# Mixer's output product in three passes of high and low parts, the second unit's product moved into the next pair's step

**Profiler page.** The page is one execution under the profiler, slowest core; times in us unless marked ns, Lnnn a source line. Parts: engine busy times, 40 slices in busy tenths (PEclk is TensorE's granted clock), DMA queues, the critical chain, the costliest instruction groups (busy, mean ns, idle before and its releaser), DMA issues. The chain is left out here.

```text
span 945.8 us, 18405 instructions
## 1 busy us (share of the span) xinstructions
PE 817.4 (86%) x5355; PEld 678.5 (72%) x5360; DVE 702.6 (74%) x1295; ACT 630.8 (67%) x1082; POOL 292.4 (31%) x292
## 2 busy tenths in 40 slices
PE   4847687858958489999999999999999999998695
PEld 3744475757845478888888888888888888887584
DVE  4997955886465368787888888788787887886744
ACT  2743751746624568788787888868788787885472
POOL 2441001435643212222222222322222222222474
PEclk9988868979977679999999999999999999999798
DMA  6002651000010322222222222222222222210001
GB/s 216 0 3 73 90 71 67 0 1 1 0 45 0 81 68 89 75 87 73 84 88 75 89 78 90 74 81 87 77 87 72 84 86 76 88 62 32 1 0 44
DMA packets 72131, 59.05 MB, mean 62 GB/s; under 512 B 37600, under 2 KB 53728, under 8 KB 71968
## 3 DMA queue, kind: packets, MB, share of 16 engines
q1 hardware_dynamic: 70732, 57.08, 20.5%
q10 hardware_dynamic: 1364, 1.53, 0.6%
HBM read 54.13 MB, written 4.46 MB: 62 GB/s over the span
## 5 line engine op out<-in xcount | busy, mean ns | idle before, releaser
L1699 DVE SCALAR_TENSOR_TENSOR arena<-ps,arena 128x511 f32<-128x511 f32 (+2 forms) x192 | 143.9, 749 | 83.9 <-ACT arena L1510 68.4
L1656 POOL TENSOR_TENSOR arena<-arena 128x512 f32<-128x512 f32 x64 | 81.7, 1276 | 216.5 <-DVE arena L1707 203.8
L1638 POOL TENSOR_TENSOR HL<-arena,HH 128x512 fp32r<-128x512 f32 x64 | 69.9, 1093 | 192.5 <-DVE arena L1707 170.7
L1435 PE MATMUL ps<-arena 128*128 128x256 f32 x512 | 127.4, 391 | 0.6 <-DVE arena L1749 0.6
L1378 PE MATMUL ps<-XH,HH 128*128 128x512 f32 x256 | 114.8, 448 | 3.6 <-POOL HL L1638 3.6
L1516 ACT ACTIVATE arena<-ps 128x512 f32<-128x512 f32 x128 | 76.0, 594 | 54.1 <-PE ps L1399 54.1
L1435 PEld LDWEIGHTS ps<-arena 128*128 128x128 f32 x512 | 91.6, 188 | 22.9 <-DVE arena L1749 6.8
L429 PE MATMUL ps<-XH,ring 128*128 128x512 f32 x224 | 89.9, 401 | 14.5 <-DVE arena L525 10.6
L1378 PE MATMUL ps<-XL,HH 128*128 128x512 f32 x256 | 102.2, 399 | 0.0
L1378 PE MATMUL ps<-XH,HL 128*128 128x512 f32 x256 | 101.8, 398 | 0.0
L1416 PE MATMUL ps<-arena 128*128 128x128 f32 x768 | 96.1, 275 | 1.4 <-DVE arena L1728 1.4
(11 more groups left out here) (219 smaller groups left out, 1806.5 us busy)
## 6 DMA issues: line engine op xcount, KB each, us to landing
arena<-in_w_zx SPq DMA_DIRECT2D x64, 256.0 KB, 2.8
arena<-cs_rows SPq DMA_DIRECT2D x64, 256.0 KB
arena<-in_w_out SPq DMA_DIRECT2D x64, 128.0 KB, 9.1
W<-in_w SPq DMA_DIRECT2D x1, 2304.0 KB, 10.4
arena<-in_w_gu SPq DMA_DIRECT2D x1, 1536.0 KB, 15.4
feature_rows<-arena SPq DMA_DIRECT2D x8, 192.0 KB, 2.6
arena<-feature_rows SPq DMA_DIRECT2D x24, 64.0 KB, 3.1
X<-in_x SPq DMA_DIRECT2D x1, 1024.0 KB, 5.8
```

Source lines behind the costliest of these rows:

```text
L1435: mm = pe.matmul(ps[:, BO0 + c // 2, (c % 2) * DIM:(c % 2 + 1) * DIM], YG[:, u % 2, c * P:(c + 1) * P], WOS[:, u % 2, :], start=False, sto ...
L1638: pool.tensor_tensor(WL[:, u % 2, :, :], WZX[:, u % 2, :, :], WH[:, u % 2, :, :].bitcast(fp32), ALU.subtract).then_inc(sem("m_wl"), 1)
L1656: pool.tensor_tensor(YA[:, back, :], YA[:, back, :], YQ[:, u % 2, :], ALU.add).then_inc(sem("m_ya"), 1)
L1699: dve.scalar_tensor_tensor(CV[:, u, s:SEQ], ps[:, BX, 0:SEQ - s], CVP[:, ds(t.tile(front, u), 1), TAPS - 1 - s:TAPS - s].squeeze(1), CV[:, ...
```

**Starting point.**

| what | value |
|---|---|
| time, median of 3 runs | 950.01 us (948.43 to 950.02) |
| the profiled execution: time, span | 947.57 us, 945.8 us |
| TensorE busy over the span | 817.4 us (86%) |
| VectorE, ScalarE, GpSimd busy over the span | 702.6, 630.8, 292.4 us |
| stretch 500 to 600 us, inside the mixer: TensorE, VectorE, ScalarE, GpSimd busy | 99.67, 83.10, 81.99, 28.00 us |
| granted TensorE clock in that stretch | 1.00 |
| output product (L1435): TensorE busy, records | 127.4 us, 512, from 355.7 to 871.8 us |

**Computes.**

```python
zxbcdt = hidden_states @ W_in
z, xbc, dt = ...                         # split of the 8384 columns
xbc = _causal_conv1d(xbc, conv_w, conv_b)    # four taps, then silu
...
y = _ssd(x, dt, A, Bm, Cm, CHUNK)        # chunks of 128 tokens
y = y + D[None, None, :, None] * x
yg = y * _silu(z)
rms = jax.lax.rsqrt(jnp.mean(ygr * ygr, axis=-1, keepdims=True) + EPS)
yn = (ygr * rms).reshape(Bsz, S, D_INNER) * norm_w
return yn @ W_out
```

**Change tried.** Each unit's YG is split into a high part (float32r, ScalarE copy, `high_out`) and a low part (GpSimd subtraction, `low_out`), and its scaled rows of W_out into a high part (the same ScalarE activation, now written as float32r) and a low part (VectorE, `low_weights`). The product is the sum of three float32r matmuls for each block of tokens. On TensorE, the second unit's product leaves the end of its step and is issued in the next step, behind `differences(A, 1)`; the first unit's product goes behind `project_z(B)`. ScalarE's `squares(a_)` is moved behind `keep_turned(A)`. TensorE's loops are written out anew with one more step outside of them.

```diff
 # TensorE
                 def product(u):
-                    pe.wait_ge(sem("m_yg"), t.at(u))
-                    pe.wait_ge(sem("m_wos"), t.at(u))
+                    pe.wait_ge(sem("m_yl"), t.at(u))
+                    pe.wait_ge(sem("m_wol"), t.at(u))
                     for c in range(CHUNKS):
-                        mm = pe.matmul(ps[:, BO0 + c // 2, (c % 2) * DIM:(c % 2 + 1) * DIM],
-                                       YG[:, u % 2, c * P:(c + 1) * P], WOS[:, u % 2, :],
-                                       start=False, stop=True, skip_group_check=True)
+                        for y, w in ((YGH, WOH), (YGL, WOH), (YGH, WOL)):
+                            mm = pe.matmul(ps[:, BO0 + c // 2, (c % 2) * DIM:(c % 2 + 1) * DIM],
+                                           y[:, u % 2, c * P:(c + 1) * P], w[:, u % 2, :],
+                                           start=False, stop=True, skip_group_check=True)
                     mm.then_inc(sem("m_out"), 1)
...
                 if fr:
                     differences(A, 1)
+                if bk and late:
+                    product(b_ - 2)
...
+                if fr:
+                    turn_x(A)
+                    project_z(B)
                 if bk:
                     product(a_)
                 if fr:
-                    turn_x(A)
-                    project_z(B)
                     turn_x(B)
-                if bk:
+                if not fr:
                     product(b_)
 # ScalarE
+                def high_out(u):
+                    act.wait_ge(sem("m_yg"), t.at(u))
+                    act.wait_ge(sem("m_out"), t.at(u - 2))
+                    act.activation(YGH[:, u % 2, :], YG[:, u % 2, :], ACT.Copy).then_inc(sem("m_yh"), 1)
...
-                if bk:
-                    squares(a_)
...
                     silu_x(A)
+                if bk:
+                    high_out(a_)
+                if fr:
                     silu_z(A)
                     keep_turned(A)
+                if bk:
+                    squares(a_)
+                if fr:
                     silu_x(B)
                 if bk:
                     scale_out(b_)
                 if more:
                     keep_high(B + 2)
+                if bk:
+                    high_out(b_)
 # GpSimd
+                def low_out(u):
+                    pool.wait_ge(sem("m_yh"), t.at(u))
+                    pool.wait_ge(sem("m_out"), t.at(u - 2))
+                    pool.tensor_tensor(YGL[:, u % 2, :], YG[:, u % 2, :], YGH[:, u % 2, :].bitcast(fp32),
+                                       ALU.subtract).then_inc(sem("m_yl"), 1)
...
                 if back is not None:
+                    low_out(a_)
                     add_squares(a_)
                 weighted(B)
                 if back is not None:
+                    low_out(b_)
                     add_squares(b_)
 # VectorE
+                def low_weights(u):
+                    tile = t.tile(back, u)
+                    dve.wait_ge(sem("m_wos"), t.at(u))
                     dve.wait_ge(sem("m_out"), t.at(u - 2))
+                    dve.scalar_tensor_tensor(WOL[:, u % 2, :], WO[:, u % 2, :],
+                                             NP_[:, ds(tile, 1)] if not isinstance(tile, int) else NP_[:, tile:tile + 1],
+                                             WOH[:, u % 2, :].bitcast(fp32), ALU.mult, ALU.subtract).then_inc(sem("m_wol"), 1)
...
                 if bk:
                     gate(a_)
+                    low_weights(a_)
...
                     weights(B, 0)
+                if bk:
+                    low_weights(b_)
```

More of the change, by code:

```diff
@@ L137, in macaron @@
         ps = ctx.enter_context(nc.psum_tensor("ps", [P, 8, HALF], fp32))
-        ARENA = 26960
+        WOL = sb("WOL", [P, 2, DIM], f32r)
+        ARENA = 26304
         arena = sb("arena", [P, ARENA])
@@ L219, in macaron @@
         XF = ma.take(DK, TOK)
+        YGH, YGL = [v[:, :, DK * 2 * P:DK * 2 * P + SEQ] for v in (HH, HL)]
+        WOH = ring[:, :, :].rearrange("p a c -> p (a c)")[:, 8 * P:8 * P + 2 * DIM].rearrange("p (u e) -> p u e", u=2)
         WH, WL = [v[:, :, 0:DK * 2 * P].rearrange("p a (k c) -> p a k c", k=DK) for v in (HH, HL)]
@@ L1078, in macaron @@
             "tensor": ["m_x", "m_z", "m_xt", "m_pi", "m_py", "m_out"],
-            "scalar": ["m_cv", "m_xs", "m_sz", "m_e", "m_wos", "m_wh", "m_xk", "m_sq"],
-            "vector": ["m_c1", "m_c2", "m_conv", "m_t1", "m_t2", "m_t3", "m_yg", "m_xw"],
-            "pool": ["m_ya", "m_wl"],
+            "scalar": ["m_cv", "m_xs", "m_sz", "m_e", "m_wos", "m_wh", "m_xk", "m_sq", "m_yh"],
+            "vector": ["m_c1", "m_c2", "m_conv", "m_t1", "m_t2", "m_t3", "m_yg", "m_xw", "m_wol"],
+            "pool": ["m_ya", "m_wl", "m_yl"],
             "sync": [],
@@ L1196, in load_wo @@
                 def load_wo(par):
-                    sp.wait_ge(sem("m_wos"), t.at(par - 2))
+                    sp.wait_ge(sem("m_wol"), t.at(par - 2))
                     sp.dma_start(WO[:, par, :],
@@ L1369, in mix_tensor, with step @@
             pe.wait_ge(sem("cj_lo"), 2)
-            def step(t, front, back, more=True, opening=False):
+            def step(t, front, back, opening=False, late=True):
                 def project(par, bank, col):
@@ L1485, in close @@
                 mm.then_inc(sem("mix_ss"), 1)
-            turns(pe, step, close)
+            step(Turn(pe, 0), 0, None)
+            step(Turn(pe, 1), 0, 0, late=False)
+            with pe.Fori(0, PAIR - 4) as k:
+                step(Turn(pe, k + 2), 0, 0)
+            step(Turn(pe, PAIR - 2), 0, 0)
+            step(Turn(pe, PAIR - 1), 0, 0)
+            step(Turn(pe, PAIR), 1, 0)
+            step(Turn(pe, PAIR + 1), 1, 1, opening=True)
+            with pe.Fori(0, PAIR - 4) as k:
+                step(Turn(pe, k + (PAIR + 2)), 1, 1)
+            step(Turn(pe, LAST - 1), 1, 1)
+            step(Turn(pe, LAST), 1, 1)
+            step(Turn(pe, LAST + 1), None, 1)
+            close(1)
         def mix_scalar(act):
@@ L1527, in scale_out @@
                     act.nop(nofuse=True)
-                    act.activation(WOS[:, u % 2, :], WO[:, u % 2, :], ACT.Copy,
+                    act.activation(WOH[:, u % 2, :], WO[:, u % 2, :], ACT.Copy,
                                    scale=NP_[:, ds(tile, 1)] if not isinstance(tile, int)
@@ L1747, in gate @@
                     dve.wait_ge(sem("m_sq"), t.at(u - 2))
+                    dve.wait_ge(sem("m_yl"), t.at(u - 2))
+                    dve.tensor_tensor(YG[:, u % 2, :], YY[:, u % 2, :], SZ[:, u % 2, :], ALU.mult).then_inc(sem("m_yg"), 1)
+                def low_weights(u):
+                    tile = t.tile(back, u)
+                    dve.wait_ge(sem("m_wos"), t.at(u))
                     dve.wait_ge(sem("m_out"), t.at(u - 2))
-                    dve.tensor_tensor(YG[:, u % 2, :], YY[:, u % 2, :], SZ[:, u % 2, :], ALU.mult).then_inc(sem("m_yg"), 1)
+                    dve.scalar_tensor_tensor(WOL[:, u % 2, :], WO[:, u % 2, :],
+                                             NP_[:, ds(tile, 1)] if not isinstance(tile, int) else NP_[:, tile:tile + 1],
+                                             WOH[:, u % 2, :].bitcast(fp32), ALU.mult, ALU.subtract).then_inc(sem("m_wol"), 1)
                 fr, bk = front is not None, back is not None
```

**Forecast.** TensorE is busy nearly all the time, but ScalarE's in-order second chain was taken to set the step: 16.4 + 1.4 + 0.1 = 17.9 us; 1.4 us over 31 steps, about 43 us, gave 993 us, range 964 to 1010.

**After the run.** The edit cost 12.9% of the run time.

The kernel became slower: 1071.72 us (1069.22 to 1073.95, 4 runs) against 949.22 us beside it, a ratio of 1.1287, 95% interval 1.1258 to 1.1316. That is 122 us, or about 4 us for each of about 31 steps. The range that was given ended at 1010 us.

A forecast was written before the change was run, and what follows sets the result against it.

The forecast's parts named there:

- The price of the product: On TensorE in the mixer: twelve float32r matmuls of 256 columns, each following the last after 0.11 us, take about 1.4 us.
- the saving: On TensorE alone: cheaper products save 0.6 us a step and a wait for the gate, 20 to 25 us in all.
- The product lengthens ScalarE's wait by its own length: Between differences(A, 1) and differences(B, 0): the second unit's 1.4 us product raises ScalarE's idle time from 1.8 to about 3.2 us.
- ScalarE's part behind the last exponential gets perhaps 0.2 us longer: Rest of the step: two more ScalarE copies, 0.5 to 0.6 us each, meet waits of only 0.33 and 0.55 us.
- VectorE (83 of 100 us busy) and GpSimd have room for their additions: In the mixer step: the new VectorE and GpSimd work fits into these engines' idle time; no time was added for it.
- TensorE waits for the exponential: Ahead of differences(A, 1): TensorE now waits for ScalarE's exponential; no size was given.
- The strongest way to the other side: ScalarE's silu part packs tighter, late product fills a TensorE wait, 0.6 us a step saved: about 932 us; chance of faster 0.14.

**Why the prediction was right in direction and far too low in size.**

The prediction was slower, 993 us with 964 to 1010 us as the range; measured were 1071.72 us.

- **Main cause of the outcome.** Waits on ScalarE's chain got longer in two places, and they cost TensorE its full clock as well. First, the second unit's product was put between `differences(A, 1)` and `differences(B, 0)`, where ScalarE has nothing else to do: with the product moved ahead of `differences(A, 1)`, and GpSimd's second subtraction brought forward for it, the kernel took 1009.95 us instead of 1071.72, and ScalarE's wait for the differences fell from 4.0 to 2.0 us a step. Second, GpSimd's new subtraction and the addition of squares behind it run while VectorE works on operands in SBUF, and VectorE's instructions there ended only 0.4 to 0.6 us after GpSimd's: with both GpSimd instructions on 8 of 512 columns and the rest left out, and all else as in the change, the kernel took 997.36 us. With both edits it took 972.23 us, 99 of the 122 us less. TensorE's new order alone, without the split into parts, made the kernel 70 us slower (1017.97 us), but that includes a wait of ScalarE for the turned x, 0.9 us more a step, that the change doesn't have.
- **The price of the product: right; the saving: too high for one product and counted once instead of twice.** Forecast were 1.4 us for twelve matmuls; in the changed kernel the first unit's product runs from 607.97 to 609.40 us, 1.43 us. The saving of 0.6 us a step took 2.00 us for the float32 product, the length of a row whose end is modelled. From its start to that of the work behind it the float32 product took 1.64 us (643.48 to 645.12 us in the kernel before), so one product saves 0.2 us, and a step has two, 0.4 us. The two errors nearly cancel, which is luck; neither is in the sum that gave 993 us.
- **The product lengthens ScalarE's wait by its own length: right.** Forecast was a rise from 1.8 to about 3.2 us a step; with GpSimd's work cut short, which leaves the order as changed, it was 3.1 us, and the time was 997 us where 993 were forecast. In the changed kernel itself this wait was 2.95 us in a step at full clock. With the late product ahead of the differences it was 2.0 us.
- **ScalarE's part behind the last exponential gets perhaps 0.2 us longer: too low.** The sum then used 0.1 us for it in the length of the step and nothing in the time (31 steps of 1.4 us; with it they are 46 us and 996 us). With both causes out, ScalarE worked about 1.0 us longer in a step, as long as its two copies, and waited 0.3 us less, 0.77 us a step in all. In the change ScalarE also waits 1.2 us a step for the second unit's gate, a wait that the forecast didn't have.
- **"VectorE (83 of 100 us busy) and GpSimd have room for their additions": the step that failed.** It took the two as independent engines with idle shares of their own. The addition ahead of the gate took 1134 ns on average instead of 556 while GpSimd worked at the same time, and it was back at 556 ns with GpSimd's work cut short. In one step it took 1.65 us. The kernel before had kept this apart: its GpSimd instructions waited for VectorE's products of weights and then ran beside the taps, which read PSUM (1.09 and 1.27 us from 637.85 us, taps from 637.97 us), or while VectorE waited for them (1.27 us from 646.79 us, taps from 648.26 us). The change ties the subtraction to ScalarE's copy instead, which comes in the middle of VectorE's work on SBUF. The Trainium skill, "SBUF — State Buffer", section "Who interferes with whom", says that a VectorE instruction with two inputs in SBUF contends with a GpSimd instruction that reads SBUF, and that whichever was issued first has the shared ports for its whole length. The trace agrees: GpSimd's addition began first (607.51 us, VectorE's 607.66), VectorE's ends 0.42 us after it, 0.14 us less than its own length, and the taps with one operand in PSUM keep 750 ns.
- **TensorE waits for the exponential: foreseen, but with no term in the sum, and not what it does to the clock.** The wait became 1.98 us in one step, and behind it the clock fell to 0.50 for about 3 us, so that the late product took 2.69 us (594.72 to 597.41) instead of 1.43. That step took 20.83 us between ScalarE's exponentials of `differences(B, 0)` (579.68 to 600.51), the next one, at full clock, 19.22 us (to 619.73). In 21 of 30 steps the late product's matmuls followed one another after 0.15 to 0.21 us on average instead of 0.12; 21 steps times 1.6 us are an estimate of 34 us. They belong to the waits: every edit that shortened the wait took them away in the stretch that was compared.
- **The strongest way to the other side** (the late product fills a stretch in which TensorE waits anyway, 932 us) didn't come about, since TensorE waits ahead of `differences(A, 1)` and the product stands behind it. Moved ahead, it does fill the wait and gives back 62 us, but not the time of the kernel before.

Of the 122 us, 99 went with the two causes, and with ScalarE's copies on 8 of 512 columns 11 more. Of the last 13 us about 6 are an estimate of what the short copies still take, and about 7 stay open.

**What to carry to other kernels.**

When an engine other than the busiest one works in a fixed order, look at where it has nothing to do, and put no more work of the busiest engine there: 1.4 us of product cost their full length in that place, although each product by itself had got shorter. Idle shares of VectorE and GpSimd are not room for each other's work: look in the timeline at what VectorE does at the moment at which the new GpSimd instruction becomes ready. Beside the taps, which read one operand from PSUM, neither engine lost time here (750 and 1092 ns, as in the kernel before); moving the new instructions there is what the rows suggest, and no run tried it. A wait added to TensorE can cost twice, once as a wait and once as half the clock behind it.

**What the runs showed of the hardware.**

- A VectorE addition of 128x384 with both operands in SBUF, 556 ns by itself, took 1.65 us beside a GpSimd addition of 1.38 us, and ended 0.42 us after it. GpSimd lost little: 1331 ns on average for that addition over the whole run, where it had 1276. A VectorE instruction that stands still in this way shows as busy and longer, not as waiting; the mean of one line in two runs shows it.
- A float32r product in three passes cost TensorE a little less than plain float32 at full clock: 1.43 us for twelve matmuls of 256 columns, against 1.64 us between the starts of the float32 product and of the work behind it (643.48 to 645.12 us in the kernel before), and 1.73 us for the first unit's with TensorE's new order alone.
- TensorE's granted clock fell to 0.50 after a wait of 1.98 us in one step and stayed at 1.00 after one of 1.96 us in the next; with GpSimd's work cut short the waits were 1.0 us a step, at most 1.8 us, and the clock was 1.00 over the compared stretch.
